# Writing out the macro loops of five engine programs as straight code

### Which function is being tuned?

```python
x = x + xattn(layernorm(x), ctx, ctx)      # softmax(q^T k / sqrt(512)) over d, then times v
x = x + ffn(layernorm(x), gate_up_packed, gate_up_scales, down_packed, down_scales)
# ffn: w_gu, w_down = dequant_fp4(...)     # 2816 x 512 and 512 x 1408, groups of 128
#      h = silu(x @ w_gate.T) * (x @ w_up.T);  y = h @ w_down.T;  return y / rms(y)
```

### What does the change do?

The loop over the middle macros becomes a Python loop at build time on all five engines, so `m` is a constant in every wait and every address. Nothing else is edited.

```diff
             next_loads(1)
-            with sp.Fori(1, MACROS - 2) as m:
+            for m in range(1, MACROS - 2):
                 store(m - 1)
...
             ffn(0, True)
-            with pe.Fori(1, MACROS - 1) as m:
+            for m in range(1, MACROS - 1):
                 ffn(m, True)
...
-            with dve.Fori(1, MACROS - 1) as m:
+            for m in range(1, MACROS - 1):
                 ffn(m, True)
...
-            with act.Fori(1, MACROS - 1) as m:
+            for m in range(1, MACROS - 1):
                 ffn(m, True)
...
-            with pool.Fori(1, MACROS - 1) as m:
+            for m in range(1, MACROS - 1):
                 ffn(m, True)
```

### What does the profiler show before the change?

How to read it: one execution, slowest core, us unless ns; L and a number is a source line. 1 busy time by engine, 2 the same in 40 slices (tenths; PEclk the granted TensorE clock), 3 DMA queues, 4 the chain that set the end, 5 groups by cost and what they waited for, 6 DMA issues and landing times.

```text
span 902.2 us, 13380 instructions
## 1 busy us (share of the span) xinstructions
PE 828.8 (92%) x3625; PEld 633.6 (70%) x3625; DVE 670.1 (74%) x1081; ACT 533.9 (59%) x978; POOL 581.4 (64%) x456
## 2 busy tenths in 40 slices
PE   3476899999999999999999999999999999999996
PEld 2255588777777678767787677777787677876775
DVE  5366787688777787778867787777976787786664
ACT  2354675657564675647565675647665485646553
POOL 4353587657765677648756677648766488555655
PEclk9686999999999999999999999999999999999999
DMA  5000200021100120010200220020200211000201
GB/s 142 0 25 24 93 1 24 1 70 47 48 24 25 48 93 24 0 71 0 93 23 0 71 93 11 13 70 1 93 23 0 71 46 47 0 0 1 93 1 47
DMA packets 17660, 35.19 MB, mean 39 GB/s; under 512 B 3774, under 2 KB 4297, under 8 KB 16585
## 3 DMA queue, kind: packets, MB, share of 16 engines
q1 hardware_dynamic: 17609, 34.67, 10.7%
HBM read 17.89 MB, written 8.39 MB: 29 GB/s over the span
## 4 chain that ended last, share of the span: by engine, by line
PE 81%; DVE 7%; issue 5%; POOL 3%; ACT 2%; DMA 0%; DVEq 0%; ACTq 0%; POOLq 0%; SPq 0%
PE psG L408 19%; PE psG L409 17%; PE psD L338 8%; PE psD L336 8%; PE psD L337 8%; PE psA L336 6%; PE psA L338 6%; PE psA L337 6%; DVE bn L706 1%; DVE part_b L790 1%; DVE part_a L790 1%; PE psA L366 1%; PE psG L393 1%; POOL diag L1395 1%; POOL xn_lo L1348 1%
## 5 line engine op out<-in xcount | busy, mean ns | idle before, releaser
L1371 POOL TENSOR_TENSOR gate_up<-part_a,part_b 128x512 f32<-128x512 f32 x176 | 250.9, 1425 | 172.0 <-DVE part_b L790 155.1
L408 PE MATMUL psG<-xT_hi,gateupT 128*128 128x512 f32 x704 | 293.2, 417 | 24.8 <-DVE part_b L790 8.7
L409 PE MATMUL psG<-xT_lo,gateupT 128*128 128x512 f32 x704 | 279.5, 397 | 0.0
L408 PEld LDWEIGHTS psG<-xT_hi,gateupT 128*128 128x128 f32 x704 | 132.7, 189 | 107.5 <-DVE part_a L790 28.9
L1133 ACT ACTIVATE part_b<-psG,gu_scale 128x512 f32<-128x512 f32 x176 | 121.0, 687 | 129.3 <-PE psG L409 128.5
L790 DVE SCALAR_TENSOR_TENSOR part_a<-psG,gu_scale,part_a 128x512 f32<-128x512 f32 x176 | 131.3, 746 | 86.3 <-PE psG L409 75.7
L1133 ACT ACTIVATE part_a<-psG,gu_scale 128x512 f32<-128x512 f32 x176 | 121.1, 688 | 100.3 <-PE psG L409 88.0
L790 DVE SCALAR_TENSOR_TENSOR part_b<-psG,gu_scale,part_b 128x512 f32<-128x512 f32 x176 | 131.5, 747 | 63.6 <-PE psG L409 62.6
L1376 POOL TENSOR_TENSOR h_lo<-h,h_hi 128x512 fp32r<-128x512 f32 x88 | 114.0, 1295 | 59.1 <-ACT h_hi L1145 58.3
L409 PEld LDWEIGHTS psG<-xT_lo,gateupT 128*128 128x128 f32 x704 | 133.7, 190 | 18.7
L336 PE MATMUL psD<-down_hi,h_hi 128*128 128x512 f32 x352 | 140.8, 400 | 1.1 <-POOL h_lo L1376 1.1
(11 more groups left out here) (103 smaller groups left out, 1172.6 us busy)
## 6 DMA issues: line engine op xcount, KB each, us to landing
x_sb<-in_x_dram SPq DMA_DIRECT2D x16, 512.0 KB, 3.3
ctx_sb<-in_ctx_dram SPq DMA_DIRECT2D x16, 512.0 KB, 4.3
x_cur<-x_new SPq DMA_DIRECT2D x8, 1024.0 KB, 4.5
out_dram<-x_cur SPq DMA_DIRECT2D x7, 1024.0 KB, 4.2
out_dram<-x_cur SPq DMA_DIRECT2D x4, 256.0 KB, 2.0
gu_words<-_ffn_gate_up_packed_dram SPq DMA_DIRECT2D x1, 704.0 KB, 7.3
dn_words<-n_L_ffn_down_packed_dram SPq DMA_DIRECT2D x1, 352.0 KB, 5.2
gu_scale_rows<-_ffn_gate_up_scales_dram SPq DMA_DIRECT2D x1, 22.0 KB
```

The lines of the kernel that those rows point to most:

```text
L408: nc.tensor.matmul(psG[n % 2][:, :], w, xT_hi[:, g, :], start=True, stop=False)
L409: nc.tensor.matmul(psG[n % 2][:, :], w, xT_lo[:, g, :], start=False, stop=True).then_inc(group_sums, 1)
L1371: nc.gpsimd.tensor_tensor(gate_up[:, k, :], part_a[:, k, :], part_b[:, k, :], ALU.add).then_inc(gate_up_done, 1)
```

### What were the times without the change?

| | |
|---|---|
| time, median of 3 runs | 903.69 us (901.34 to 904.29) |
| the profiled execution's own time | 903.98 us |
| its span | 902.2 us |
| instructions | 13380 |
| PE busy | 828.8 us (92%) |
| DVE, ACT, POOL busy | 670.1, 533.9, 581.4 us |
| mean granted TensorE clock | 0.975 of full speed |

### What happened to the run time?

The edit saved 2.8% of the run time.

The written-out kernel takes 878.6 us (877.42 to 879.01) against 903.99 us (median of four runs; the table of the time before has the first three), a ratio of 0.9723 (95% interval 0.9702 to 0.9744): 25 us less, where 7 were forecast. Instructions in the profile fall from 13380 to 11603; the busy instructions of every engine are as many as before.

A forecast was written before the change was run, and what follows sets the result against it. The prediction took TensorE to bound the kernel from macro 0 on (busy 89.37 of 90 us). Returns and constant waits summed to 903.7 - 6.2 - 1 = 896.5 us, range 891.5 to 901 us.

The forecast's parts named there:

- The clearest such place is the loop's return: At the middle-macro loop's jump back, TensorE waits on ScalarE's 1.98 us of issue; first return 1.37 us longer than loop entry.
- About 5 x 1.25 = 6 us: Saving at five returns of six passes, 1.25 us each, a little under 1.37 because two later pieces are shorter.
- Constant waits ... I allow 1 us: Register work leaves ScalarE's and VectorE's path back to TensorE; mostly hidden behind busy TensorE, 1 us saved as an estimate.
- Fresh code arrives late: Rival: two 1.5 us code-fetch stalls in each of six macros, 18 us, about 915 us; slower by over 0.3%: 0.06.

### Why was the prediction right in its direction and far too small?

**The main cause: who starts first.** The change saved 25 us, not the 7 forecast. The largest single part, 9 to 11 us, comes from a change of order that the prediction did not have at all. At one place in each middle macro, about 35 us after the loop's return, VectorE's silu product releases VectorE's next product and a GpSimd addition at the same moment, and the one that starts second is held up: VectorE's product takes 0.69 us when it starts first and 1.81 us when it starts second; GpSimd's addition takes 1.29 and 1.81 us. VectorE empties a bank that TensorE waits for, so TensorE lost 1.8 us in each of six macros, counting a second collision that the first one causes. Swapping the order of that one pair of waits, with every loop kept, took the kernel from 903.0 to 891.8 us; swapping it in the written-out kernel took it from 878.6 to 887.3 us. Writing out GpSimd's loop alone took it from 903.0 to 892.8 us.

The Trainium skill, page "SBUF — State Buffer", section "Who interferes with whom", says that a VectorE instruction with two SBUF inputs contends with a GpSimd instruction that reads SBUF, and that "Issue order, not op shape, decides who blocks." The traces agree: 0.69 and 1.81 us for one VectorE instruction, by start order alone. Where VectorE reads one of its two tensors from PSUM (the bank emptying, L790), the mean is 746 ns before and after, and the longest 754.

**"The clearest such place is the loop's return": right, and ScalarE's.** The forecast was that ScalarE's pause at each of five returns stops TensorE and that straight code removes it. Writing out ScalarE's loop alone gave 893.7 us, 9.2 less than the 903.0 of the kernel before, with nothing left of the hole, and writing out TensorE's, VectorE's and the transfer queue's loops while ScalarE's stayed gave 899.4 us with ScalarE's 1.90 us of issue still on the chain.

**"About 5 x 1.25 = 6 us": mis-sized.** The stretch around the return took 9.3 us less in the profile of the full change, 9.6 with ScalarE's loop alone. The forecast measured one return, up to the third group sum (5.64 against 4.27 us), and then took 1.25 in place of 1.37 because two later pieces of "issue" on the chain, 1.84 and 1.79 us, looked shorter than 1.98. That compared two measures: 1.98 is ScalarE's idle time in the timeline, and on the chain the first return has 1.80, so the three were alike. The last two were longer. Between the branch and its next instruction ScalarE's sequencer paused 2.4 us at the first three returns and 2.6 and 3.1 us at the last two, and over the twenty matmuls around each of the five the kernel before lost 1.5, 1.5, 2.0, 1.8 and 2.7 us. After the third and the fifth the granted clock was also down for 3.4 us. The pause and the clock were not separated.

**"Constant waits ... I allow 1 us": the step that failed.** Two things were put together here that are different. The plain cost of register instructions is indeed small: TensorE's, VectorE's and the queue's loops together are worth 3.9 us, and 1.7 of it lies in a stretch where another collision between VectorE and GpSimd falls differently. The prediction named only ScalarE's and VectorE's path back to TensorE: it put the changed waits of GpSimd at nothing and did not look at what GpSimd's start does to VectorE. With GpSimd's loop alone written out they were worth 10.1 us. The trace of before had the sign: VectorE's product had a mean of 914 ns, and the same instruction took 692 ns at its median, 1825 at its most. It had the straight case too: in macros 0 and 7, which were written out already, the product at this place took 0.69 us, in the six passes of the loop 1.81 to 1.83.

**"Fresh code arrives late": did not happen.** The strongest way to the other side was 915 us, if the six bodies per engine had come in too late for the engines. Instruction transfers rose from 0.52 to 0.75 MB, and TensorE is busy 89.2 to 89.9 of 90 us in the stretches of all six middle macros.

**What adds up and what stays open.** ScalarE's return (9.2 us) and the order of start (10.1 us) are separate: both loops written out together gave 882.6 us, 20.7 less. With the 3.9 us of the other three loops that is 24.6 of 25.4 us. The fit is closer than the measurements warrant, since each difference has a 95% interval of 2 to 3 us either way. In the profiles 2.4 us more lie before the first macro boundary, in code that did not change. About 1.3 of it is in macro 0, where a silu product of VectorE took 1.67 us against 0.68 and the granted clock was down for 3.4 us in the kernel before and not in the one after; which of the two cost the time is open, and the change did not touch either directly. Another 2.3 us are spread over the passes in small pieces, and those I did not take apart. Nor are all collisions gone: in the written-out kernel VectorE's product still has a mean of 850 ns and a longest of 1551.

### What carries over to other kernels?

When a product on VectorE and an operation on GpSimd wait for the same semaphore, look at which starts first and at the spread of their durations (minimum, median, maximum), not at the mean: an instruction that takes 0.7 us in some places and 1.8 in others, as here, points to a collision, and the engine that TensorE waits for should win it. The order of two waits in front of one instruction can settle that for nothing. If some passes of the loop are written out already, compare the same instruction in a written-out pass and in a looped one. When reading a loop's cost, compare a whole pass with a straight one, and ask of each engine's loop separately whether another engine waits behind its return.

### What was not expected of the hardware?

The return is dear on one engine only. Between the compare-and-branch and the sequencer's next instruction, the kernel with all loops has 2.4 to 3.1 us on ScalarE over the five returns, 0.2 to 0.3 us on VectorE and GpSimd, and 0.06 us on TensorE. Its chain of waits at the first return (start us, us, what), where the first ACTq piece ends with the branch:

```profile
293.75 0.04 ACTq L1323
293.80 0.59 ACT xT_hi L1124
294.38 1.80 issue
296.18 0.06 ACTq L1323
```

At the second return an 8 KB transfer of an instruction queue starts 0.9 us after the branch (at 398.1 us, lasting 0.8), and the like stands in all five returns of that kernel and in none of the kernel with ScalarE's loop alone written out, where the other four engines still return. The Trainium skill, page "Runtime: NRT & Kernel Launch", section "Instruction fetch mechanics", says that a taken branch whose target is outside the two pages held forces a fetch before execution goes on. The transfers on ScalarE's returns fit that; why the other engines' returns escape it was not tried.

The TensorE clock was granted in full (2.4 GHz) through every middle macro of the four kernels in which ScalarE's loop is written out. In the four in which it is a loop, a stretch of 3.4 us at the lower level (1.2 GHz) follows 4 of the 20 returns profiled, and begins 1.3 to 2.1 us after TensorE has resumed. A return is not its only occasion: a stretch of the same length stands at 100 us, in macro 0, in three kernels, one of them with ScalarE's loop written out. Stretches of 17 us behind three returns of the kernel with all loops; the columns are the window, its length, the busy time of PE, PEld, DVE, ACT and POOL, the granted clock, the DMA share and GB/s:

```profile
396.00:413.00 17.00, 14.40 (x63) 10.12 (x62) 12.74 (x22) 10.50 (x21) 9.70 (x8) 1.00 0.17 63
500.00:517.00 17.00, 15.74 (x65) 11.58 (x63) 12.94 (x22) 10.69 (x21) 10.12 (x8) 0.90 0.18 63
708.00:725.00 17.00, 14.97 (x57) 10.86 (x56) 12.39 (x21) 9.92 (x20) 9.35 (x8) 0.90 0.18 63
```

The written-out kernel behind the second of these boundaries:

```profile
487.00:504.00 17.00, 16.20 (x72) 12.20 (x71) 13.57 (x23) 12.80 (x25) 12.69 (x10) 1.00 0.18 63
```

What these short stretches cost by themselves was not separated from the holes.
